# Experts in 22 tiles of two 64-slot halves, with one fixed buffer for the second half's weights

### What does this kernel compute?

```python
def _L2_ffn_ref(x, router_kernel_DE, kernel_gating_EDF, kernel_up_EDF, kernel_down_EFD):
    logits_BSE = jnp.einsum('BSD,DE->BSE', x, router_kernel_DE)
    probs_BSE = jax.nn.softmax(logits_BSE.astype(jnp.float32), axis=-1)
    weights_BSK, indices_BSK = jax.lax.top_k(probs_BSE, TOP_K)      # TOP_K = 2
    norm_weights_BSK = jax.nn.softmax(weights_BSK, axis=-1)
    one_hot_BSKE = jax.nn.one_hot(indices_BSK, num_classes=E, dtype=x.dtype)
    full_weights_BSE = jnp.sum(one_hot_BSKE * norm_weights_BSK[..., None], axis=2)
    act_BSEF = jax.nn.silu(jnp.einsum('BSD,EDF->BSEF', x, kernel_gating_EDF))
    fuse_BSEF = act_BSEF * jnp.einsum('BSD,EDF->BSEF', x, kernel_up_EDF)
    down_BSED = jnp.einsum('BSEF,EFD->BSED', fuse_BSEF, kernel_down_EFD)
    return jnp.einsum('BSED,BSE->BSD', down_BSED, full_weights_BSE)
```

### What does the change do?

A tile is now two halves of 64 slots, each with an expert of its own; experts get whole halves (at most 44), so there are 22 tiles. A matmul of a tile is done as two, with 64 columns of weights each, which write partitions 0 to 63 and 64 to 127 of the bank. The first half reads the weights from EW by a register; the second half's are copied by ScalarE (gate, up) and VectorE (down) to the buffer W1. The halves add to a table each (a token's two experts may be in one tile); the second table is filled with zeros during the attention before, and both are loaded and added at the end. The 37 repeated rows are not routed; they are loaded from their own rows of the tables. TensorE's order in a tile is new too. Left out below are constants, shapes and semaphores that follow from this.

```diff
@@ -36,7 +36,9 @@
 for _b in range(NBLK):
     KEYS.append(KEYS[-1] + PER * min((_b + 1) * BLOCK, T))
 DECAYS = R + KEYS[-1]
-NS = (2 * TOK + 8 * 127) // 128
+NH = (2 * B * T + 8 * 63) // 64
+NS = -(-NH // 2)
+SUMS = B * T + 128
 
 
 def after(eng, sem, n):
@@ -314,10 +317,17 @@
             @block.sync
             def _(sp):
                 load_next(sp, next_loads, next_sem)
+                if route:
+                    sp.wait_ge(blank_set, 1)
+                    sp.dma_start(core.dram["expert_sums"][SUMS:SUMS + B * T, :].rearrange("(p n) d -> p n d", p=2 * T),
+                                 blank[:2 * T].unsqueeze(1).broadcast_to([2 * T, B // 2, D])).then_inc(blank_out, 16)
+                    sp.wait_ge(blank_out, 16)
 
             @block.gpsimd
             def _(pool):
                 nc.gpsimd.memset(P[:, :, :, T:64], 0.0).then_inc(zeroed, 1)
+                if route:
+                    nc.gpsimd.memset(blank[:], 0.0).then_inc(blank_set, 1)
                 nc.gpsimd.memset(V[:], 0.0)
                 pool.drain()
                 for e in range(2):
@@ -2248,11 +2258,17 @@
     RING = 6
     rows, sums = core.dram["expert_rows"], core.dram["expert_sums"]
     SPLIT = [slice(0, 96), slice(96, R)]
+    AGAIN = NT * R - B * T
+    WHOLE = NT - 1
+    PAIR = [slice(0, 64), slice(64, 128)]
 
     with ExitStack() as stack:
         st = Stage(core, stack, "L2f")
         sb = lambda n, s, d=F32: stack.enter_context(nc.sbuf_tensor(f"L2f_{n}", s, d))
         EW = sb("EW", [128, NEX, WE])
+        W1 = sb("W1", [128, WE])
+        Z = cols(EW[:, 0, 0:NT * D], NT, D)
+        GATE, UP, DOWN = (slice(n * KD * NF, (n + 1) * KD * NF) for n in range(3))
@@ -2299,25 +2315,32 @@
             @block.sync
             def _(sp):
                 for p in SPLIT:
-                    sp.dma_start(by_tile(rows, p, 0, NT), X[p, :, :]).then_inc(rows_out, 16)
+                    sp.dma_start(by_tile(rows, p, 0, WHOLE), X[p, 0:WHOLE, :]).then_inc(rows_out, 16)
+                sp.dma_start(rows[WHOLE * R:B * T, :], X[AGAIN:R, WHOLE, :]).then_inc(rows_out, 16)
...
                 for p in SPLIT:
-                    sp.dma_start(by_tile(sums, p, 0, NT), X[p, :, :]).then_inc(sums_out, 16)
+                    sp.dma_start(by_tile(sums, p, 0, WHOLE), X[p, 0:WHOLE, :]).then_inc(sums_out, 16)
+                sp.dma_start(sums[WHOLE * R:B * T, :], X[AGAIN:R, WHOLE, :]).then_inc(sums_out, 16)
                 sp.wait_ge(y_done, 2)
...
                 sp.wait_ge(added, 16 * NS)
                 for g, (t0, k) in enumerate(ENDS):
-                    for p in SPLIT:
-                        sp.dma_start(X[p, t0:t0 + k, :], by_tile(sums, p, t0, k)).then_inc(back[g], 16)
+                    k = min(k, WHOLE - t0)
+                    for first, into in ((0, X), (SUMS, Z)):
+                        table = sums[first:first + B * T, :]
+                        for p in SPLIT:
+                            sp.dma_start(into[p, t0:t0 + k, :], by_tile(table, p, t0, k)).then_inc(back[g], 16)
+                        if g == len(ENDS) - 1:
+                            sp.dma_start(into[:R, WHOLE, :], table[B * T - R:, :]).then_inc(back[g], 16)
 
             @block.gpsimd
             def _(pool):
                 def gather(j):
                     if j == 0:
-                        pool.wait_ge(rows_out, 32)
+                        pool.wait_ge(rows_out, 48)
                         pool.wait_ge(source_done, 1)
                     after(pool, x2_ps, j - (RING - 1))
                     nc.gpsimd.indirect_dma_start(xs[:, j % RING, :], None, rows[:, :],
@@ -2369,16 +2392,30 @@
                     after(act, y_ps, j - 1)
                     nc.scalar.activation(HT[:, j % 2, :], core.bank(4), ACT.Copy).then_inc(ht_done, 1)
 
+                def second_half(j, part, sem):
+                    nc.scalar.activation(W1[:, part], EW[:, owns[j], part], ACT.Copy).then_inc(sem, 1)
+
+                act.wait_ge(owner_done, 1)
+                owns = {0: act.value_load(expert_of[0:1, 1:2], min_val=0, max_val=NEX - 1)}
+                act.wait_ge(gates_in, 16 * NEX)
+                second_half(0, GATE, gate_1)
+                act.wait_ge(ups_in, 16 * NEX)
+                second_half(0, UP, up_1)
                 x_T(0)
                 for j in range(NS + 1):
+                    if j >= 1:
+                        h_T(j - 1)
                     if j + 1 < NS:
                         x_T(j + 1)
+                        owns[j + 1] = act.value_load(expert_of[0:1, 2 * j + 3:2 * j + 4], min_val=0, max_val=NEX - 1)
                     if j < NS:
                         act.wait_ge(g_ps, j + 1)
                         after(act, prod_done, j - 1)
                         nc.scalar.activation(act_[:, j % 2, :], core.bank(j % 2), ACT.Silu).then_inc(silu_done, 1)
-                    if j >= 1:
-                        h_T(j - 1)
+                    if j + 1 < NS:
+                        second_half(j + 1, GATE, gate_1)
+                        act.wait_ge(u_ps, j + 1)
+                        second_half(j + 1, UP, up_1)
                 tail.on_act(act, 1)
                 tail.on_act(act, 2, 9, 2)
 
@@ -2419,7 +2456,9 @@
                     V.tensor_tensor(hot[:R, u], ids[:R, 0:NEX].unsqueeze(1).broadcast_to([R, NT, NEX]),
                                     idf[:R, :, u:u + 1].broadcast_to([R, NT, NEX]), ALU.is_equal)
                 dve.drain()
-                V.tensor_tensor(both[:R], hot[:R, 0], hot[:R, 1], ALU.add).then_inc(both_done, 1)
+                V.tensor_tensor(both[:R], hot[:R, 0], hot[:R, 1], ALU.add)
+                dve.drain()
+                V.memset(both[:AGAIN, WHOLE], 0.0).then_inc(both_done, 1)
                 dve.wait_ge(top_exp, 1)
                 V.tensor_reduce(col[:R, :, 0], g2[:R], AX.X, ALU.add)
                 dve.drain()
@@ -2459,6 +2498,8 @@
                 dve.drain()
                 V.scalar_tensor_tensor(inside_b[:R], which[:R], -128.0, slot[:R], ALU.mult, ALU.add)
                 V.tensor_copy(which_b[:R], which[:R])
+                dve.drain()
+                V.memset(which_b[:AGAIN, :, WHOLE], 128.0)
                 dve.drain()
                 for u in range(2):
                     V.tensor_tensor(tiles[:R, u], ids_b[:R, 0:NS].unsqueeze(1).broadcast_to([R, NT, NS]),
@@ -2518,16 +2559,35 @@
                     after(dve, added, 16 * (j - 1))
                     V.tensor_scalar(Y[:, j % 2, :], core.bank(5)[:, 0:D], wslot[:, j:j + 1], None, ALU.mult).then_inc(y_done, 1)
 
+                owns = {}
+
+                def second_half(j):
+                    V.tensor_copy(W1[:, DOWN], EW[:, owns[j], DOWN]).then_inc(down_1, 1)
+
+                owns[0] = dve.value_load(expert_of[0:1, 1:2], min_val=0, max_val=NEX - 1)
                 for j in range(NS + 1):
                     if j < NS:
                         dve.wait_ge(silu_done, j + 1)
                         dve.wait_ge(u_ps, j + 1)
                         after(dve, ht_ps, j - 1)
                         V.tensor_tensor(H[:, j % 2, :], core.bank(2 + j % 2), act_[:, j % 2, :], ALU.mult).then_inc(prod_done, 1)
+                    if j == 0:
+                        dve.wait_ge(downs_in, 16 * NEX)
+                        second_half(0)
                     if j >= 1:
+                        if j < NS:
+                            owns[j] = dve.value_load(expert_of[0:1, 2 * j + 1:2 * j + 2], min_val=0, max_val=NEX - 1)
                         weigh(j - 1)
+                        if j < NS:
+                            second_half(j)
+
+                def add_second(g):
+                    t0, k = ENDS[g]
+                    V.tensor_tensor(X[:R, t0:t0 + k], X[:R, t0:t0 + k], Z[:R, t0:t0 + k], ALU.add)
+
                 for g in range(2):
-                    dve.wait_ge(back[g], 32)
+                    dve.wait_ge(back[g], 64)
+                    add_second(g)
                     tail.stats(g)
                 tail.on_dve(dve, 0)
                 dve.drain()
@@ -2589,9 +2650,11 @@
                         mm = nc.tensor.transpose(core.bank(6 + j % 2)[:, c * 128:(c + 1) * 128], xs[:, j % RING, c * 128:(c + 1) * 128], core.ident[:, :])
                     mm.then_inc(x2_ps, 1)
 
-                def half(j, bank, first, sem):
+                def half(j, bank, part, sem):
                     for c in range(KD):
-                        mm = nc.tensor.matmul(core.bank(bank), xsT[:, j % 2, c, :], EW[:, expert[j], first + c * NF:first + (c + 1) * NF],
+                        own = EW[:, expert[j], part.start + c * NF:part.start + (c + 1) * NF]
+                        nc.tensor.matmul(core.bank(bank)[PAIR[0], :], xsT[:, j % 2, c, PAIR[0]], own, start=c == 0, stop=c == KD - 1)
+                        mm = nc.tensor.matmul(core.bank(bank)[PAIR[1], :], xsT[:, j % 2, c, PAIR[1]], cols(W1[:, part], KD, NF)[:, c],
                                               start=c == 0, stop=c == KD - 1)
```

(63 more changed lines are left out.)

### Where does the old version spend its time?

The page is one execution under the profiler, slowest core; times in us unless marked ns, Lnnn a source line. Parts: engine busy times, 40 slices in busy tenths (PEclk is TensorE's granted clock), DMA queues, the critical chain, the costliest instruction groups (busy, mean ns, idle before and its releaser), DMA issues. The chain is left out here.

```text
span 1148.0 us, 25356 instructions
## 1 busy us (share of the span) xinstructions
PE 932.5 (81%) x10044; PEld 709.3 (62%) x10044; DVE 587.7 (51%) x1275; ACT 488.4 (43%) x908; POOL 328.0 (29%) x428
## 2 busy tenths in 40 slices
PE   4889857499999799869994599999179999989564
PEld 4878625377777557558873366666067777777332
DVE  3575666456666279744564322122354456432575
ACT  3345557455555289625540122222123334432454
POOL 0211311543442000020231244443345454531101
PEclk9999878698999789889995699999687999986775
DMA  6200030200000100000005952232220000000001
GB/s 188 103 3 2 3 115 1 78 1 2 0 0 1 43 1 1 0 6 2 3 3 205 350 148 47 46 46 29 53 82 3 2 2 3 3 2 2 1 1 43
DMA packets 22842, 46.54 MB, mean 41 GB/s; under 512 B 4575, under 2 KB 14591, under 8 KB 22094
## 3 DMA queue, kind: packets, MB, share of 16 engines
q1 hardware_dynamic: 17550, 37.93, 9.4%
q0 software_dynamic: 5184, 7.08, 3.8%
HBM read 37.75 MB, written 7.25 MB: 39 GB/s over the span
## 5 line engine op out<-in xcount | busy, mean ns | idle before, releaser
L2594 PE MATMUL psum<-L2f_EW,weights_even 128*128 x216 | 102.9, 600 | 0.4 <-ACT weights_even L2365 0.4
L2526 DVE TENSOR_TENSOR weights_even<-psum,weights_even 128x512 f32<-128x512 f32 x27 | 18.7, 691 | 105.7 <-PE psum L2594 105.7
L2332 POOL DMA_INDIRECT expert_sums<-weights_even,L2f_target x27 | 42.8, 1584 | 94.0 <-DVE weights_even L2519 83.7
L1026 PE MATMUL psum<-L_cT,weights_odd 128*128 128x222 f32 (+1 forms) x192 | 48.6, 386 | 9.2 <-DVE L_by_sin L915 8.0
L2594 PEld LDWEIGHTS psum<-L2f_EW,weights_even 128*128 128x128 f32 x216 | 37.5, 193 | 28.0 <-issue 27.9
L2211 PE MATMUL psum<-weights_even,L1f_H 128*111 128x256 f32 x176 | 46.7, 421 | 8.5 <-DVE L1f_H L2142 8.4
L2365 ACT ACTIVATE weights_even<-psum 128x256 f32<-128x256 f32 x27 | 10.4, 384 | 98.0 <-PE psum L2589 98.0
L2627 PEld LDWEIGHTS psum<-L2f_EW,weights_even 128*128 128x128 f32 x216 | 41.0, 190 | 17.6 <-issue 13.4
L2627 PE MATMUL psum<-L2f_EW,weights_even 128*128 x216 | 51.1, 379 | 0.8 <-ACT weights_even L2370 0.8
L915 DVE TENSOR_TENSOR L_by_cos<-psum,vectors_odd 128x444 f32<-128x444 f32 (+1 forms) x48 | 26.5, 552 | 47.9 <-PE psum L1026 47.5
L854 ACT ACTIVATE L_PT<-psum 101x296 f32<-101x296 f32 x32 | 13.3, 417 | 81.5 <-PE psum L1067 80.9
(11 more groups left out here) (429 smaller groups left out, 2512.2 us busy)
## 6 DMA issues: line engine op xcount, KB each, us to landing
L2f_EW<-experts SPq DMA_DIRECT2D x24, 512.0 KB, 13.1
weights_even<-L_w SPq DMA_DIRECT2D x4, 1024.0 KB
patch_ring<-patches SPq DMA_DIRECT2D x11, 333.0 KB, 3.4
weights_odd<-L_wqkv SPq DMA_DIRECT2D x2, 768.0 KB
out<-X SPq DMA_DIRECT2D x10, 111.0 KB
expert_rows<-X SPq DMA_DIRECT2D x1, 1056.0 KB, 5.3
expert_sums<-X SPq DMA_DIRECT2D x1, 1056.0 KB, 17.1
weights_odd<-L_wo SPq DMA_DIRECT2D x1, 1024.0 KB, 8.4
```

Of the source, the lines that this page charges most:

```text
L1026: mm = nc.tensor.matmul(bank[:, h * NC2:h * NC2 + width(u)], wu[:, (2 * g + h) * 128:(2 * g + h + 1) * 128], cT[:, u % 2, n // 4, 0:width( ...
L2332: nc.gpsimd.indirect_dma_start(sums[:, :], bass.IndirectOffsetOnAxis(ap=target[:, j:j + 1], axis=0), Y[:, j % 2, :], None, compute_op=ALU. ...
L2594: mm = nc.tensor.matmul(core.bank(bank), xsT[:, j % 2, c, :], EW[:, expert[j], first + c * NF:first + (c + 1) * NF], start=c == 0, stop=c ...
```

### What were the times without the change?

| what | before |
|---|---|
| median of three runs | 1156.51 us |
| profiled execution, its span | 1148.0 us |
| PE busy | 932.5 us (81%) |
| DVE busy | 587.7 us (51%) |
| ACT busy | 488.4 us (43%) |
| POOL busy | 328.0 us (29%) |
| instructions | 25356 |

### Faster or slower?

The edit saved 1.1% of the run time.

The changed kernel took 1141.15 us in the median, the kernel before, run beside it, 1163.47 us; the ratio is 0.9885 with a 95% interval of 0.9837 to 0.9933, 1.2% faster. On the 1156.51 us that the prediction started from this makes 1143 us. A second measurement in five rounds gave 1136.75 against 1150.78 us, a ratio of 0.9848 (0.9812 to 0.9883).

A forecast was written before the change was run, and what follows sets the result against it. TensorE was taken to bound the expert loop, busy 157.17 of 158.00 us. Sum: 1156.5 - 22 (loop) + 5 (end) - 0.5 (routing) = 1139 us, range 1129 to 1151.

The forecast's parts named there:

- Two halves run at once: Expert loop: halves writing partitions 0 to 63 and 64 to 127 overlap; rival without overlap 113 us more, slower chance 0.07.
- The seam: Each tile of the expert loop: 0.2 to 0.5 us, say 0.33, on top of 5.82; loop 135 us, 22 less.
- a last half that runs alone: Tile of the expert loop: one of two named sources of the 0.2 to 0.5 us added per tile.
- the change of the array: Tile of the expert loop: switching between whole and half, the other named source of the 0.2 to 0.5 us.
- The copies are hidden: Expert loop: ScalarE's two copies, about 1.1 us each, and VectorE's one, about 1.2, fit beside over 1.5 us of TensorE work.
- The end gives back 5 us: End of the experts' stage: loading two tables and adding them costs 5 us, additions and later landing together.
- Three additions: End of the stage: additions over 2816 columns at about 1.2 ns (0.69 us for 512) make 3.4 us.
- later landing: End of the stage: first statistics wait for four transfers; with the 3.4 us of additions this makes 5 us.
- the issue of ten transfers: End of the stage: two tables need ten transfers instead of six that took 2.75 us to issue.
- The routing: Routing: changes by under 1 us, entered in the sum as 0.5 us less.
- The zero fill beside the attention: Attention stage: filling the second table with zeros runs beside it; the sum has no term for it.

### Why was the prediction right?

The kernel became 1.2% faster (ratio 0.9885, interval 0.9837 to 0.9933; 0.9848 when measured again in five rounds) because the experts' loop, which is bound by TensorE, has 22 tiles instead of 27, and a tile that is done as two halves of 64 columns costs hardly more than a whole one: 6.12 against 5.82 us. The loop fell from 165.1 to 143.6 us; 4.7 us of the 21.5 were given back at the stage's end and 0.6 at its start, so that the stage went from 218.0 to 201.7 us. Forecast were 1139 us from 1156.5; the measured ratios make it 1143 and 1139.

- **Two halves run at once.** This was the step on which all hung, and it was read from another stage of the same kernel, where matmuls of 37 columns that write partitions 0 and 64 in turn were 52 ns apart and not the 107 ns that a pass over 128 columns takes alone. It held at 64 columns and 512 streamed: the halves' passes start within 0.01 us of each other. The counter-proof: with both halves of the down product in the same columns of the array, the second issued behind the first, the sixteen passes ran one after the other, the second half 1.73 us late, and a tile took 7.83 us, 36.5 us more over the loop. Issued in that order but in columns of its own, the second half was only 0.87 us late, so the shared columns cost the rest. The Trainium skill, "TensorEngine Tiling (Array Packing)", section "Key Properties", says that tiles of the array work independently and can run matmuls in parallel; the traces agree.
- **The seam.** Forecast as 0.2 to 0.5 us a tile, 0.33 in the sum; measured 0.30. With TensorE's order of the kernel before, in which whole and half matmuls change over twice as often, the tile took 6.41 us, and with whole matmuls, everything else kept, 5.81. So a change to half columns and back costs 0.30 us, 6.6 us over the loop, and the new order saves as much again. The forecast had named two causes, a last half that runs alone and the change of the array; no half ran alone, and the timeline has the extra time around the changes. The Trainium skill, "TensorEngine Tiling (Array Packing)", section "Key Properties", says that a change of the tiling mode drains the engine; a seam at each change agrees with that, though no trace here shows the draining itself.
- **The copies are hidden.** Forecast 1.1 us each on ScalarE, measured 1.05; on VectorE forecast 1.2, measured 0.69. The forecast scaled up the multiplication of two operands, one of them in PSUM, that took 0.69 us for 512 columns. It is the operation and not PSUM that made the difference: additions of two operands in on-chip memory, without PSUM, took 0.69 us for 512 columns and 1.22 us for 1024, the copy 0.69 us for 1024. The error was without effect. With the copies made for the first tile only, the tile stayed at 6.12 us.
- **The end gives back 5 us.** Measured 4.7. Three additions took 3.40 us as forecast, with some luck: the forecast put them at 1.2 ns a column and named a step of 0.69 us for 512 columns, which is 1.35 ns a column and would make 3.8 us. Without the second table's read-back the end was 18.1 us, so that the table is the whole cause. Besides the additions it is later landing: the first addition started 4.18 us after the first issue, where the first statistics of before had started after 2.77. The forecast laid this in part on the issue of ten transfers, which was miscounted: there are fourteen, issued in 6.6 us; with the issue split over two queues it was over after 3.4 instead of 6.6 us, but the first addition started no sooner (4.39 us) and the end, 22.9 us, stayed in the scatter of the unedited one (22.7 to 23.9). So the transfers themselves set the landing.
- **The routing.** Forecast 0.5 us shorter, it was 0.6 us longer to the first expert matmul. The zero fill beside the attention cost nothing, as forecast: that stage took 110.5 and 110.6 us.

The sum of these, -16.3 us in the experts' stage against -17.5 forecast, was nearly right. The larger uncertainty lay elsewhere: the attention stage behind the experts, with the same code, took 252.2 us in one profile of the changed kernel and 243.2 us in another, at granted clocks of 0.87 and 0.90. In the first profile this hid 9 of the 16 us, and whoever compared only the spans (1148.0 and 1141.7 us) would have found 6.3 us and looked for a cost that isn't there. In the second the stages ahead of the experts took 629.9 us at a clock of 0.87 instead of 615.6 at 0.90, and the span, 1148.9 us, showed no gain at all. Of the five tiles saved, one comes from the repeated tokens that are no longer routed; that alone in the kernel before was worth 4.1 us of the stage (ratio 0.9965, interval 0.9934 to 0.9996), and the halves about 12.

What was not tried is reading the second half's weights without a copy, or with the expert's number as a constant; since the copies cost no time in the loop, little hangs on it.

### What carries over to other kernels?

Work that must come in blocks pays for its padding in whole tiles; if a tile can be split into halves that write different partitions of PSUM from 0 and from 64, smaller blocks cost TensorE no columns, only a seam at each change between whole and half matmuls (0.30 us for the pair here), so gather the half matmuls of a tile together. Alternate the halves in the instruction stream: issued one half after the other, they overlap only in part (7.03 or 7.88 us a tile here, depending on how much is grouped, where alternating takes 6.12). And compare stages, not spans: here the unchanged attention stage differed by up to 12 us and the stages ahead of the experts by up to 18 between twelve profiles, the longer ones at the lower granted clock.

### What did the runs show of the hardware?

- Float32 matmuls of 64 columns each that use different columns of the array do not always start in the order of the program. With the first half's four passes (two float32 matmuls) issued ahead, the second half still started 0.02 us after the first; with eight ahead it started with the fifth pass, 0.87 us late over 256 columns and 1.77 us late over 512. When both wrote the same columns, it started behind all eight, 1.73 us late over 256. The Trainium skill, "TensorE: Matmul & The Clock Gate", section "The mechanism", says that matmuls keep the order of the program in start and end; for starts the traces here show otherwise across columns (0.02 us where four passes over 512 columns take 1.7), and the measurement decides.
- Fourteen transfers of 2.5 MB in all, read back in three groups, were issued from two queues in 3.4 us instead of from one in 6.6. The first two groups were there no sooner for it: after 4.39 and 9.66 us, where it had been 4.18 and 8.67. The third was there before 14.8 us instead of at 15.3.
- A change of TensorE from matmuls of 128 columns to pairs of 64 and back cost 0.30 us: a tile took 5.81, 6.12 and 6.41 us with none, one and two of them.
- VectorE copied 1024 float32 columns within on-chip memory in 0.69 us; an addition of two operands of the same length took 1.22 us.
